# Loading and splitting the expert weights during the last attention batch, and a reordered opening, in a fused transformer kernel

### Which function is being tuned?

```python
# x: (4, 1024, 128) f32
x = x + attn_a(layernorm(x))   # 8 heads of 128, full attention, relative positions from a feature table (192 features)
x = x + ffn(layernorm(x))      # gated top-2 of 8 experts, all 8 computed densely; W1 (8, 512, 128), Wo (128, 256)
x = x + attn_b(layernorm(x))   # 16 heads of 8, one shared key/value head, causal
x = x + ffn(layernorm(x))      # the same weights again

def ffn(x):
    out = 0
    for e in range(8):
        a, b = split(x @ W1[e].T + b1[e])          # 256 columns each
        out += ((a * sigmoid(b)) @ Wo.T + bo) * comb[..., e]
    return out
```

### Which lines change?

- W1's high part, half of its low part, and Wo's parts get memory of their own. The other half of W1's low part (experts 4 to 7) lies in the tile that held the values of batches 0 and 2. The staging buffers `w1st` and `w1r` hold two experts, in memory that head mixing used earlier.
- GpSimd issues the loads on its own queue, after the last head's weights are made, and does the correcting subtraction of all eight experts. ScalarE and VectorE split expert k at step 212 + 4k of the 256 steps of the first attention, Wo at step 244.
- The feed-forward no longer waits for weights; TensorE doesn't wait in `first_attention_done` any more. The other engines do, and GpSimd clears `maskq` and `K` after that wait.
- In the opening the weights of head 0 are loaded and mixed first. The second half of the layernorm comes after `prod`. The table's copy (`cut`) comes earlier, its multiplication by the mask moves from VectorE to GpSimd, and its last operation stands before `g`. Mixing and product of head 1, and the bias on x, move into steps 0 and 1.
- The loads of x for batches 1 to 3 move from SyncE's queue ahead of step 0 to ScalarE's queue in steps 4, 12 and 20. The split of the router's weights moves from the front of the list to step 26.

```diff
-    p = splits(0)(0, 6) + [("x_bias", 0), ("table",), ("mix", 0), ("load", 1), ("prod", 0, 7)]
-    p += [("u", 0, 0, 2), ("u", 0, 1, 3), ("copy", 0), ("g", 0, 4)]
+    ln = splits(0)(0, 6)
+    p = [("mix", 0), ("load", 1)] + ln[:4] + [("prod", 0, 7)] + ln[4:] + [("cut",)]
+    p += [("u", 0, 0, 2), ("u", 0, 1, 3), ("copy", 0), ("table",), ("g", 0, 4)]
     for t in range(3):
         p += [("r", t, 0), ("r", t, 1), ("r", t, 2), ("rout", t)]
         if t:
             p.append(("rin", t - 1))
-    p += [("u", 1, 0, 5), ("u", 1, 1, 6), ("copy", 1), ("mix", 1), ("load", 2), ("prod", 1, 7)]
-    extra = {}
+    p += [("u", 1, 0, 5), ("u", 1, 1, 6), ("copy", 1)]
+    extra = {0: [("mix", 1), ("load", 2), ("x_bias", 0)], 1: [("prod", 1, 7)], 26: [("route",)]}
+    for b in range(1, B):
+        extra.setdefault(8 * b - 4, []).append(("x_load", b))
+    for k in range(E + 1):
+        extra.setdefault(64 * (B - 1) + 20 + 4 * k, []).append(("w1", k))
...
+        self.Wh, self.Wl = keep("w1h", [128, E, 512], F32R), keep("w1l", [128, E // 2, 512], F32R)
+        self.nat0 = keep("nat0", [128, 2, 8, 128], F32R)
+        late = self.nat0[:, :, :, :].rearrange("p a k n -> p (a k n)").rearrange("p (k n) -> p k n", n=512)
+        self.w1l = [self.Wl[:, k, :] for k in range(E // 2)] + [late[:, k, :] for k in range(E // 2)]
+        self.oh, self.ol = keep("woh", [128, 2, 128], F32R), keep("wol", [128, 2, 128], F32R)
...
+                self.wst, self.gst = st("wst", [128, 3, 128]), st("gst", [128, 2, 96])
+                self.wx = st("wx", [128, 896])
+                self.wsh, self.wsl = st("wsh", [128, 896], F32R), st("wsl", [128, 896], F32R)
+            self.w1st, self.w1r = sb("w1st", [128, 2, 512]), sb("w1r", [128, 2, 512])
...
-        self.Wh, self.Wl = sb("Wh", [128, E, 512], F32R), sb("Wl", [128, E, 512], F32R)
-        self.oh, self.ol = sb("oh", [128, 2, 128], F32R), sb("ol", [128, 2, 128], F32R)
...
-            self.w1st, self.w1r = (c.enter_context(nc.sbuf_tensor(n, [128, E, 512], F32)) for n in ("wst", "wr"))
...
+    def bottom_row(self, e, out, name, sem, cs):
+        v = self.dr[name][:, cs]
+        e.dma_start(out[0:127, :], bass.AP(v.tensor, v.offset, [[0, 127], [1, cs.stop - cs.start]])).then_inc(sem, 16)
+        e.dma_start(out[127:128, :], v[1:2, :]).then_inc(sem, 16)
...
+        weight_loads(0)
         e.dma_start(self.x[:, 0:8, :], xin[:, 0:8, :]).then_inc(self.d_x[0], 16)
-        weight_loads(0)
         e.dma_start(self.bias[:, :, :], dr["bias_a"].rearrange("d (a h) -> d a h", a=2)).then_inc(S["d_bias"], 16)
         e.dma_start(self.f0[:, :], bass.AP(dr["feat0"].tensor, 0, [[0, 128], [1, 96]])).then_inc(S["d_f0"], 16)
         e.dma_start(self.tmask[:, :], dr["tmask"]).then_inc(S["d_tmask"], 16)
         e.dma_start(self.raw[0], dr["feat_a"]).then_inc(S["d_tab"], 16)
         e.dma_start(self.raw[1], dr["feat_b"]).then_inc(S["d_tab"], 16)
-        for b in range(1, B):
-            e.dma_start(self.x[:, 8 * b:8 * b + 8, :], xin[:, 8 * b:8 * b + 8, :]).then_inc(self.d_x[b], 16)
...
-        w1 = dr["w1t"].rearrange("d (e h) -> d e h", e=E)
-        for k in range(E):
-            e.dma_start(self.w1st[:, k, :], w1[:, k, :]).then_inc(self.d_w1[k], 16)
-            bottom_row(self.w1r[:, k, :], "w1r", self.d_w1[k], slice(512 * k, 512 * k + 512))
-        e.dma_start(self.ost, dr["wo_f"].rearrange("(k p) d -> p k d", p=128)).then_inc(S["d_wo"], 16)
...
+        e.wait_ge(S["d_tmask"], 16)
+        for k, n in enumerate((128, NFB)):
+            e.wait_ge(S["tab_hi"], k + 1)
+            e.tensor_scalar(self.raw[k], self.raw[k], self.tmask[0:n, 2 * k + 1:2 * k + 2], None, ALU.mult).then_inc(
+                S["tab_cut"], 1)
+        w1 = self.dr["w1t"].rearrange("d (e h) -> d e h", e=E)
+        e.wait_ge(S["prod_mm"], H)
+        for k in range(-1, E):
+            if k > 0:
+                e.wait_ge(S["w1_lo"], k)
+            if k + 1 < E:
+                e.dma_start(self.w1st[:, (k + 1) % 2, :], w1[:, k + 1, :]).then_inc(self.d_w1[k + 1], 16)
+                self.bottom_row(e, self.w1r[:, (k + 1) % 2, :], "w1r", self.d_w1[k + 1], slice(512 * k + 512, 512 * k + 1024))
+            else:
+                e.dma_start(self.w1st[:, 0, 0:256].rearrange("p (k d) -> p k d", k=2),
+                            self.dr["wo_f"].rearrange("(k p) d -> p k d", p=128)).then_inc(S["d_wo"], 16)
+            if k >= 0:
+                st = self.w1st[:, k % 2, :]
+                e.wait_ge(self.d_w1[k], 48)
+                e.tensor_tensor(st, st, self.w1r[:, k % 2, :], ALU.subtract).then_inc(S["w1_sub"], 1)
+
         self.first_attention_done(e)
-        for k in range(0, E, 2):
-            e.wait_ge(self.d_w1[k], 48)
-            e.tensor_tensor(self.w1st[:, k, :], self.w1st[:, k, :], self.w1r[:, k, :], ALU.subtract).then_inc(S["w1_even"], 1)
+        e.memset(self.maskq[:, :], 0.0).then_inc(S["const"], 1)
+        e.wait_ge(S["const"], 4)
+        e.affine_select(out=self.maskq[:, 384:512], in_=self.maskq[:, 384:512], compare_op=ALU.is_ge, fill=NEG,
+                        **cond).then_inc(S["const"], 1)
         e.memset(self.K[:, :, :, :].bitcast(F32), 0.0).then_inc(S["b_kzero"], 1)
...
-        if f == 0:
-            self.first_attention_done(e)
...
     def scalar_attention_a(self, e):
         S, ps = self.S, self.ps
-        e.wait_ge(S["wg_diff"], 1)
-        e.activation(self.wgh[:, :], self.wgs[:, :], ACT.Copy).then_inc(S["wg_hi"], 1)
+        xin = self.dr["q"].rearrange("(n p) d -> p n d", p=128)
         for u in self.plans[0]:
             if u[0] in ("ln_total", "ln_turn", "gt_place"):
                 self.scalar_side(e, u)
-            elif u[0] == "table":
+            elif u[0] == "x_load":
+                ns = slice(8 * u[1], 8 * u[1] + 8)
+                e.dma_start(self.x[:, ns, :], xin[:, ns, :]).then_inc(self.d_x[u[1]], 16)
+            elif u[0] == "route":
+                e.wait_ge(S["wg_diff"], 1)
+                e.activation(self.wgh[:, :], self.wgs[:, :], ACT.Copy).then_inc(S["wg_hi"], 1)
+            elif u[0] == "w1":
+                k = u[1]
+                if k < E:
+                    e.wait_ge(S["w1_sub"], k + 1)
+                    e.activation(self.Wh[:, k, :], self.w1st[:, k % 2, :], ACT.Copy).then_inc(S["w1_hi"], 1)
+                else:
+                    e.wait_ge(S["d_wo"], 16)
+                    e.activation(self.oh[:, :, :].rearrange("p k d -> p (k d)"), self.w1st[:, k % 2, 0:256],
+                                 ACT.Copy).then_inc(S["wo_hi"], 1)
+            elif u[0] == "cut":
                 e.wait_ge(S["d_tab"], 32)
                 for k in range(2):
                     e.activation(self.cut[k], self.raw[k], ACT.Copy).then_inc(S["tab_hi"], 1)
...
-            for k in range(E):
-                if k % 2 == 0:
-                    e.wait_ge(S["w1_even"], k // 2 + 1)
-                else:
-                    e.wait_ge(S["w1_odd"], k // 2 + 1)
-                e.activation(self.Wh[:, k, :], self.w1st[:, k, :], ACT.Copy).then_inc(S["w1_hi"], 1)
-            e.wait_ge(S["d_wo"], 16)
-            e.activation(self.oh[:, :, :], self.ost, ACT.Copy).then_inc(S["wo_hi"], 1)
...
     def vector_attention_a(self, e):
         S, ps, x = self.S, self.ps, self.x
-        e.wait_ge(S["d_wg"], 16)
-        e.wait_ge(S["d_wgr"], 32)
-        e.tensor_tensor(self.wgs[:, :], self.wgs[:, :], self.wgr[:, :], ALU.subtract).then_inc(S["wg_diff"], 1)
-        e.wait_ge(S["wg_hi"], 1)
-        e.tensor_tensor(self.wgl[:, :], self.wgs[:, :], self.wgh[:, :].bitcast(F32), ALU.subtract).then_inc(S["wg_lo"], 1)
         for u in self.plans[0]:
             if u[0][0:3] in ("ln_", "gt_"):
                 self.vector_side(e, u)
@@ -1128,13 +1151,28 @@
                     e.wait_ge(S["d_bo"], 16)
                 xs = x[:, 8 * b:8 * b + 8, :]
                 e.tensor_tensor(xs, xs, over(self.bo[:, :], (0, 8), (1, 128)), ALU.add).then_inc(S["x_bias"], 1)
+            elif u[0] == "route":
+                e.wait_ge(S["d_wg"], 16)
+                e.wait_ge(S["d_wgr"], 32)
+                e.tensor_tensor(self.wgs[:, :], self.wgs[:, :], self.wgr[:, :], ALU.subtract).then_inc(S["wg_diff"], 1)
+                e.wait_ge(S["wg_hi"], 1)
+                e.tensor_tensor(self.wgl[:, :], self.wgs[:, :], self.wgh[:, :].bitcast(F32), ALU.subtract).then_inc(S["wg_lo"], 1)
+            elif u[0] == "w1":
+                k = u[1]
+                if k == E // 2:
+                    e.wait_ge(S["pv_mm"], 128 * (B - 1))
+                if k < E:
+                    e.wait_ge(S["w1_hi"], k + 1)
+                    e.tensor_tensor(self.w1l[k], self.w1st[:, k % 2, :], self.Wh[:, k, :].bitcast(F32),
+                                    ALU.subtract).then_inc(S["w1_lo"], 1)
+                else:
+                    e.wait_ge(S["wo_hi"], 1)
+                    e.tensor_tensor(self.ol[:, :, :].rearrange("p k d -> p (k d)"), self.w1st[:, k % 2, 0:256],
```

(72 more changed lines are left out.)

### What does the profiler show before the change?

One profiled execution on the slowest core, in us unless ns is written; L12 is line 12 of the kernel. 1 busy time (PEld: TensorE's weight loads), 2 busy tenths in 40 slices (PEclk: granted clock), 3 DMA queues, 4 the chain that ended last, 5 costly groups with the idle time before them and its releaser, 6 DMA issues.

```text
span 2919.9 us, 45160 instructions
## 1 busy us (share of the span) xinstructions
PE 2631.4 (90%) x14496; PEld 2047.8 (70%) x14496; DVE 2041.6 (70%) x5231; ACT 1656.7 (57%) x3430; POOL 355.0 (12%) x782
## 2 busy tenths in 40 slices
PE   2899999999999999999997079988998989998998
PEld 1688788888888888888886067765555555554777
DVE  3576776767767677677664078869777776773887
ACT  2566666666666666666664044544666656565454
POOL 0000000000000000000000123321221221222344
PEclk9999999999999999999999589978999999999999
DMA  2655556566655566556663100000000000000000
GB/s 84 206 203 205 183 200 209 200 214 207 211 205 201 205 214 214 205 195 205 214 208 110 51 6 1 1 1 1 1 1 1 1 1 1 1 1 1 9 8 15
DMA packets 98467, 321.63 MB, mean 110 GB/s; under 512 B 11556, under 2 KB 25508, under 8 KB 98020
## 3 DMA queue, kind: packets, MB, share of 16 engines
q1 hardware_dynamic: 98234, 318.74, 31.9%
HBM read 158.53 MB, written 157.29 MB: 108 GB/s over the span
## 4 chain that ended last, share of the span: by engine, by line
PE 77%; DVE 11%; ACT 5%; SPq 3%; issue 3%; DMA 1%; POOL 0%; DVEq 0%; ACTq 0%; POOLq 0%
PE ps L238 7%; PE ps L240 7%; PE ps L239 7%; PE ps L608 7%; PE ps L583 5%; PE ps L582 5%; PE ps L721 4%; PE ps L759 4%; PE ps L621 4%; PE ps L623 4%; PE ps L622 4%; PE ps L653 4%; PE ps L741 4%; PE ps L654 4%; PE ps L655 4%
## 5 line engine op out<-in xcount | busy, mean ns | idle before, releaser
L874 ACT ACTIVATE a_Ph<-ps 128x512 fp32r<-128x512 f32 x512 | 305.9, 597 | 474.5 <-PE ps L608 474.4
L1177 DVE CUSTOM_DVE_ANT_0 a_sp<-ps,a_sp 128x1024 f32<-128x1024 f32 x256 | 313.3, 1224 | 184.8 <-PE ps L240 178.9
L952 ACT ACTIVATE r_P<-ps 128x512 f32<-128x512 f32 (+3 forms) x768 | 327.7, 491 | 187.5 <-PE ps L741 183.2
L1183 DVE TENSOR_TENSOR a_Pl<-ps,a_Ph 128x512 fp32r<-128x512 f32 x512 | 349.3, 682 | 10.1 <-ACT a_Ph L874 9.8
L582 PE MATMUL ps<-a_fa,a_ua 128*128 128x384 f32 (+2 forms) x960 | 327.2, 353 | 5.0 <-DMA a_ub<-a_ua 2.6
L903 ACT ACTIVATE r_y<-ps 128x256 f32<-128x256 f32 x512 | 194.4, 385 | 220.9 <-PE ps L655 215.0
L867 ACT ACTIVATE a_sp<-a_sp,a_nm 128x1024 f32<-128x1024 f32 x256 | 295.0, 1152 | 29.4 <-DVE a_nm L1177 29.3
L608 PE MATMUL ps<-ident,a_sp 128*128 128x128 f32 x2048 | 309.0, 273 | 0.0
L653 PE MATMUL ps<-r_Wh,p_xh 128*128 128x512 f32 x512 | 223.0, 436 | 92.1 <-DVE r_Wl L1212 44.6
L721 PE MATMUL ps<-r_K,r_Q 128*128 128x512 f32 (+3 forms) x768 | 281.9, 402 | 18.0 <-DVE r_mx L1339 12.6
L608 PEld LDWEIGHTS ps<-ident,a_sp 128*128 128x128 f32 x2048 | 250.7, 141 | 61.6 <-issue 0.4
(11 more groups left out here) (203 smaller groups left out, 5631.0 us busy)
## 6 DMA issues: line engine op xcount, KB each, us to landing
scr<-a_rt SPq DMA_DIRECT2D x256, 576.0 KB, 3.1
a_sp<-scr SPq DMA_DIRECT2D x256, 512.0 KB, 4.4
a_wc<-wsp SPq DMA_DIRECT2D x24, 512.0 KB, 5.5
wsp<-a_wc SPq DMA_DIRECT2D x8, 512.0 KB, 4.6
a_ub<-a_ua SPq DMA_DIRECT2D x64, 44.0 KB
x<-in_q SPq DMA_DIRECT2D x4, 512.0 KB, 15.9
wst<-in_w1t SPq DMA_DIRECT2D x8, 256.0 KB
out<-x SPq DMA_DIRECT2D x4, 512.0 KB, 3.2
```

Of the source, the lines that this page charges most:

```text
L952: e.activation(self.P[:, pt, off:512], ps[:, bank, off:512], ACT.Exp).then_inc(S["b_exp"], 1)
L1177: e.tensor_tensor_reduce(out=w, in0=ps[:, 2:4, :].rearrange("p a n -> p (a n)"), in1=w, scale=-1.0, scalar=3e38, op0=ALU.add, op1=ALU.min, ...
L1183: e.tensor_tensor(self.Pl[:, n % 3, :], ps[:, 4 + n % 2, :], self.Ph[:, n % 3, :].bitcast(F32), ALU.subtract).then_inc(S["p_lo"], 1)
```

### How long did it take before?

| what | value |
|---|---|
| median of 3 runs | 2920.83 us |
| the profiled execution's own time | 2921.59 us |
| its span | 2919.9 us |
| TensorE matmul busy over the span | 2631.4 us (90%) |
| VectorE, ScalarE, GpSimd busy | 2041.6, 1656.7, 355.0 us |
| TensorE busy in 1200 to 1400 us (first attention) | 199.15 of 200 us, granted clock 0.99 |
| VectorE, ScalarE busy in the same stretch | 142.91, 126.92 us |
| TensorE busy in 1600 to 1610 us (weights being loaded) | 0.00 of 10 us, granted clock 0.50 |

### What was predicted before the run?

Two stretches in which TensorE stands still, behind the first attention and at the opening, were taken to bound the kernel where the change acts. Sum as written: 2920.8 - 91 - 28 + 3 + 2 = 2808 us, range 2793 to 2827.

### Did it help?

New time over old: 0.9597, so faster.

| | before | after |
|---|---|---|
| median | 2918.69 us (4 runs, 2914.81 to 2924.42) | 2799.55 us (4 runs, 2798.36 to 2808.06) |
| ratio | | 0.9597, 95% interval 0.9571 to 0.9622 |
| profiled execution, its own time | 2921.59 us | 2800.01 us |
| span | 2919.9 us | 2798.3 us |

The account below looks back on a forecast made before the run.

Parts of the forecast that it names:

- The seam: Behind the first attention, only loading and splitting weights lies before the first sigmoid; the feed-forward can begin 91 us earlier.
- The risk that the prediction named: GpSimd's queue delivers the 127-fold row far slower than 11 us, attention stalls, the opening gains nothing: about 2970 us; slower, chance 0.03.
- The opening: Ahead of attention, mixing starts at about 9 us, the first relative-position product at 36 to 40, not 65.8: 28 us saved.
- What the opening waited for: VectorE's start at 31.0 us waited for the router's weights, issued after SyncE spent 19.6 us on three loads of x.
- The splits under attention: Inside the first attention, nine copies of 0.63 us and nine similar subtractions should hide almost wholly: 3 us cost.
- The clearing of K: 6.9 us on GpSimd, hidden under the loads before, now at the head of the feed-forward: about 2 us cost.
- Mixing of head 1: In steps 0 and 1 of the first attention, it replaces the same work ahead of them: 0 us net.

Follow-up runs that it names:

- the weights' part alone: The kernel after, with the opening put back to that of the kernel before: 2826.25 us against 2916.19, ratio 0.9693.
- the opening alone: The kernel before, with the opening of the kernel after and the expert weights still loaded behind the first attention: 2894.43 us against 2916.19, ratio 0.9924.

### Why was the prediction right in sum, and which of its steps were not?

Main cause: in the kernel before TensorE did next to nothing in two stretches, and the change takes out nearly all of the one and a part of the other. By the traces 91.3 us were won in the seam, the stretch behind the first attention where the experts' weights were loaded and split, and 26.5 us in the opening, the stretch ahead of the attention's first steps, out of a measured gain of 119 us (2918.69 to 2799.55, ratio 0.9597). With the weights' part alone the kernel took 2826.25 us (ratio 0.9693), with the opening alone 2894.43 (ratio 0.9924); the two gains, 89.9 and 21.8 us, add up to 112 us, and each is known to about 5 us.

Below, the lead is how much earlier an event comes than in the kernel before, and a step is one of the 256 steps of the first attention, named by the start of VectorE's sum of its scores.

- **The seam, forecast 91 us: right in size, half understood.** The prediction held that only loading and splitting lay there, and took 11 us for an expert as the price of its load. It was the price of one transfer on one queue. Per expert, 254 KB are one row read 127 times, and on SyncE's queue that transfer ran at about 25 GB/s, with its packets of 84 ns one after another, where the W1 block beside it reached 335 GB/s. Issued by GpSimd in the same place behind the attention, the same loads made the stretch 32 us long instead of 91, and the kernel took 2858.20 us. So 59 of the 91 us are the queue's way of doing one transfer, and only the other 32 needed to be hidden under the attention. The trace agrees with the Trainium skill, page "DMA: Bandwidth & Descriptors", section "Why a DMA increments its semaphore by 16 and not by 1": a transfer of 127 partitions issued by SyncE runs on one DMA engine, and one issued by GpSimd can be spread over all 16.
- **The risk that the prediction named was on the wrong queue.** It feared that GpSimd's queue would bring the row that is read 127 times far slower than 11 us, and the kernel would take 2970 us. The row landed in 4.4 us (median). The danger was the queue that the change leaves: with the same loads in the last batch but on SyncE's queue the kernel took 2867.55 us, 68 us more, because stores and reloads of scores queue up behind the row. In the steps of the eight splits 66 us were lost: TensorE stood still for 46 us, and its matmuls took 20 us longer, at a mean granted clock of 0.90 instead of 0.99. The prediction didn't see how much hung on the choice of the queue; in that it was lucky.
- **The opening, forecast 28 us: 26.5 us.** VectorE starts at 9.2 us as estimated. The first relative-position product came at 41.0 us, not at 36 to 40. The mask wasn't parallel work on GpSimd: its two multiplications took 10.9 us there against 1.3 us each on VectorE, and VectorE's next operation on the table took 5.8 us beside the second of them instead of 2.35. With the mask back on VectorE the product starts at 38.4 us, inside the forecast, but the time doesn't change measurably (2798.91 us). The Trainium skill, page "SBUF — State Buffer", section "Who interferes with whom", says that a VectorE instruction with two inputs in SBUF contends with a GpSimd instruction that reads SBUF. The trace agrees: the long instruction started 0.03 us behind GpSimd's second multiplication and ended 0.4 us behind it. It can't have stood still for all of that time, as its own 2.35 us would then have come on top.
- **What the opening waited for: put down to the wrong transfer.** The prediction had VectorE wait for the router's weights, issued after SyncE had spent 19.6 us on three loads of x. The wait was there, but the loads of x were little of it: with them gone from the queue SyncE was still held for 17.2 us (7.25 to 24.5 us), at a row of 32 bytes. In both kernels the hold lies in the time in which the second part of the feature table comes in, from about 12 us on in only two packets at a time, until 25.4 us before and 24.5 us after. Moving the router's split alone, with the loads of x left in place, gave 12 us; VectorE then stood 14.6 us for the bias, issued at 28.9 us. With the loads of x moved the bias is issued at 24.5 us, only 4.4 us earlier. So of the 13 us by which the first relative-position product still comes earlier in the kernel after (54.1 to 41.0 us), I estimate that at most 4.4 us come from moving the loads of x and the others from the new order of the units; no run has one without the other.
- **The splits under attention, forecast 3 us: 0.0.** The lead over the kernel before is 26.5 us at step 208 and at step 248. TensorE was busy for 169.0 of the 169 us around seven of them, and ScalarE and VectorE took the work in time they idled anyway.
- **The clearing of K, forecast 2 us: 2.1 us.** It stands on the chain for 6.9 us, but GpSimd's sums catch up. The lead falls from 117.75 us at the first sigmoid of the feed-forward to 115.7 at the seventeenth; with the weights' part alone it falls from 92.4 to 90.3, and with the opening alone, where the clearing is hidden as before, it stays at 21.9 to 22.0.
- **Mixing of head 1, forecast 0 net: right.** The lead is 32.5 us at step 0, where that work is no longer ahead, and 26.6 us at step 4, against 24.8 at the product.

Sum: 91.3 + 26.5 - 2.1 is 115.7 us at the seventeenth sigmoid; the prediction's terms for the same stretches make 114 us (and its whole sum, as written, gives 2806.8 us, not 2808). The two traces differ by 121.6 us, and the other 6 us arise in stages that the change doesn't touch. Nothing ties them to the change: from the first sigmoid to the end the kernel took 1233.7 us before and 1229.8 after, and where those stages are as in the kernel before it took 1228.3 us (opening alone), 1231.4 (router's split alone) and 1223.4 (loads in the seam, on GpSimd's queue). These times go with TensorE's granted clock, which was at its lower level (0.50) for 151.6 us of that stretch before, 137.5 after, and for 136.0, 142.6 and 124.3 us in the three others. The prediction had no term for this, so that much of the 119 us is outside what it explains.

### What carries over to other kernels?

Before hiding a slow load under other work, ask why it is slow: read its rate and its spacing of packets, and try the transfer in another form or from another queue. Where a row is broadcast to 127 partitions, a queue that puts it on one DMA engine makes everything behind it on that queue late, so it must not share a queue with transfers that are needed every few microseconds. A wait at the front of an engine's list need not be alone; look for the next unit that needs something issued late on the same queue before counting on its full length. And where an issuing engine is held at a transfer, look at what the transfers ahead of it are doing before blaming the one on that line.

### What did the runs show of the hardware that was not expected?

- The row repeated 127 times, on SyncE's queue: 254 KB at about 25 GB/s, 84 ns a packet of 2 KB; on GpSimd's queue 4.4 us to landing, while the attention's own transfers ran beside it. GpSimd spent 1.6 us on issuing the three transfers of one expert.
- The table's second part (86 partitions of 8 KB, 688 KB) was issued at 5.7 us and landed at about 25.6 us in the kernel with the mask on VectorE, 35 GB/s. It now sets when the table can be made:

```profile
5.68 19.94 DMA a_sp<-in_feat_b
```

- A tiny transfer can hold its issuing engine for long. In the kernel after, the single row of 32 bytes that completes the router's correction kept SyncE for 17.2 us (7.25 to 24.5 us), behind the tables' loads; in the kernel before, the three loads of x stand in that place with 19.6 us. In the seam of before it was the single row behind the repeated one that held SyncE for up to 9.97 us. The line that shows the time need not be the transfer that costs it.
